# Per-bank waits and signals in the second interaction layer, and another order of GpSimd's lookups

### What does this kernel compute?

```python
e = jnp.stack([tbl_f[ids[:, f]] for f in range(39)], axis=1)      # 1024 x 39 x 16
x1 = relu(einsum('bhd,bmd,shm->bsd', e, e, W1) + b1)              # s = 128
x2 = relu(einsum('bhd,bmd,shm->bsd', x1, e, W2) + b2)             # s = 128, h = 128
h = concatenate([x1.sum(-1), x2.sum(-1), dense_ctx], axis=1)      # 272 columns
h = relu(h @ W_top1 + b_top1)
h = relu(h @ W_top2 + b_top2)
y = h @ W_top3
```

### What does the change do?

TensorE signals each of the two banks of a pair-bank when its three matmuls are done (`s_y_first`, then `s_y`), and before writing a bank it waits only for that bank to be drained. ScalarE takes the four fields of the first bank and then the four of the second, instead of alternating. VectorE keeps alternating; its first operation waits for the first bank and its second for the second. From pair 4 on GpSimd issues two more lookups ahead of `middle_fields`, and none ahead of `last_two` and `whole_sum`.

```diff
+CALM = 4
...
-        def drained(n):
+        def drained(n, sub=1):
             kind, p, j = BANKS[n]
-            if kind == "L":
-                return s_fy, last_count(j)
-            return (s_stt, stt_count(p, j)) if kind == "D" else (s_fy, act_count(p, j))
+            if kind == "D":
+                return s_stt, stt_count(p, j) - (1 - sub)
+            count = last_count(j) if kind == "L" else act_count(p, j)
+            return s_fy, count - (1 - sub) * len(fields(kind, j))
...
+                    calm = p >= CALM
...
+                    look_ahead(2 if calm else 0)
                     if then < PAIRS:
                         middle_fields(then)
...
-                    look_ahead(1)
+                    look_ahead(0 if calm else 1)
                     if then < PAIRS:
                         last_two(then)
-                    look_ahead(1)
+                    look_ahead(0 if calm else 1)
                     if then < PAIRS:
                         whole_sum(then)
... ScalarE, scaled_fields (last_scaled_fields alike)
-                    act.wait_ge(s_y, nth + 1)
-                    for k, m in enumerate(fields("A", j)):
-                        for sub in range(2):
+                    for sub in range(2):
+                        act.wait_ge(s_y if sub else s_y_first, nth + 1)
+                        for k, m in enumerate(fields("A", j)):
                             nc.scalar.activation(fy[:, p % 2, sub, m - MD, :], ...
... VectorE
-                        dve.wait_ge(s_y, nth + 1)
                         for k, m in enumerate(fields("D", j)):
                             for sub in range(2):
+                                if k == 0:
+                                    dve.wait_ge(s_y if sub else s_y_first, nth + 1)
... TensorE, layer2
-                    if nth >= RING:
-                        pe.wait_ge(*drained(nth - RING))
...
                     for sub in range(2):
...
+                        if nth >= RING:
+                            pe.wait_ge(*drained(nth - RING, sub))
                         nc.tensor.matmul(y, x1h[:, t % 2, at], w2h[:, cols], start=True, stop=False)
                         nc.tensor.matmul(y, x1h[:, t % 2, at], w2l[:, cols], start=False, stop=False)
...
                         mm = nc.tensor.matmul(y, x1l[:, t % 2, at], w2h[:, cols], start=False, stop=True)
-                    mm.then_inc(s_y, 1)
+                        mm.then_inc(s_y if sub else s_y_first, 1)
```

More of the change, by code:

```diff
@@ L348, in cin_tower @@
         s_x1l = sem("s_x1l")
+        s_y_first = sem("s_y_first")
         s_y = sem("s_y")
@@ L581, in last_scaled_fields @@
                     act.wait_ge(s_fsum, ADDS_PER_PAIR * p)
-                    act.wait_ge(s_y, nth + 1)
-                    for k, m in enumerate(fields("L", j)):
-                        for sub in range(2):
+                    for sub in range(2):
+                        act.wait_ge(s_y if sub else s_y_first, nth + 1)
+                        for k, m in enumerate(fields("L", j)):
                             nc.scalar.activation(fy[:, (p - 1) % 2, sub, m - MB * D_LAST, :],
```

### Where does the old version spend its time?

One profiled execution on the slowest core, in us unless ns is written; L12 is line 12 of the kernel. 1 busy time (PEld: TensorE's weight loads), 2 busy tenths in 40 slices (PEclk: granted clock), 3 DMA queues, 4 the chain that ended last, 5 costly groups with the idle time before them and its releaser, 6 DMA issues.

```text
span 1191.0 us, 18921 instructions
## 1 busy us (share of the span) xinstructions
PE 1156.7 (97%) x4942; PEld 896.0 (75%) x4942; DVE 1072.7 (90%) x3821; ACT 688.4 (58%) x2167; POOL 898.7 (75%) x930
## 2 busy tenths in 40 slices
PE   5999999999999999999999999999999999999997
PEld 3577777777777777777777777777777777877776
DVE  4578888999999999999999779999999999999976
ACT  3665555656655656665565546566566656666532
POOL 7898988888888888888887777888887455544532
PEclk9999999999999999999999999999999999999998
DMA  6111111111111111111111111111111000000000
GB/s 197 8 7 6 6 7 6 7 6 7 6 7 7 7 6 7 7 6 7 6 7 7 6 7 5 6 7 7 7 6 6 1 1 1 1 1 1 1 1 1
DMA packets 170378, 11.98 MB, mean 10 GB/s; under 512 B 163630, under 2 KB 169262, under 8 KB 170141
## 3 DMA queue, kind: packets, MB, share of 16 engines
q1 hardware_dynamic: 160029, 8.13, 7.7%
q0 software_dynamic: 10240, 2.64, 2.9%
HBM read 8.31 MB, written 0.00 MB: 7 GB/s over the span
## 4 chain that ended last, share of the span: by engine, by line
PE 62%; DVE 15%; ACT 12%; issue 6%; POOL 4%; DMA 0%; POOLq 0%; DVEq 0%; ACTq 0%; SPq 0%
PE ps L931 17%; PE ps L932 15%; PE ps L935 15%; DVE acc L813 14%; ACT fy L574 9%; PE ps L903 3%; PE ps L965 3%; PE ps L885 2%; POOL looked L442 2%; ACT ps L607 1%; ACT zh L606 1%; PE ps L898 1%; PE ps L899 1%; PE ps L901 1%; PE ps L873 1%
## 5 line engine op out<-in xcount | busy, mean ns | idle before, releaser
L813 DVE SCALAR_TENSOR_TENSOR acc<-ps,e,acc 128x128 f32<-128x128 f32 x3186 | 846.9, 344 | 67.4 <-PE ps L935 62.7
L451 POOL TENSOR_TENSOR fy<-fy 128x512 f32<-128x512 f32 (+1 forms) x256 | 402.8, 1573 | 191.9 <-ACT fy L574 183.9
L931 PE MATMUL ps<-w2h,x1h 128*128 128x512 f32 (+1 forms) x1280 | 525.7, 411 | 14.9 <-DVE acc L813 7.5
L932 PE MATMUL ps<-w2l,x1h 128*128 128x512 f32 (+1 forms) x1280 | 495.3, 387 | 0.0
L935 PE MATMUL ps<-w2h,x1l 128*128 128x512 f32 (+1 forms) x1280 | 494.8, 387 | 0.5 <-DVE x1l L760 0.5
L574 ACT ACTIVATE fy<-ps,e 128x128 f32<-128x128 f32 x1536 | 415.9, 388 | 90.2 <-PE ps L935 89.4
L442 POOL DMA_INDIRECT looked<-in_table,rows x320 | 308.6, 964 | 58.1 <-POOL fy L451 24.2
L931 PEld LDWEIGHTS ps<-w2h,x1h 128*128 128x128 f32 x1280 | 240.9, 188 | 116.1 <-DVE acc L813 37.1
L935 PEld LDWEIGHTS ps<-w2h,x1l 128*128 128x128 f32 x1280 | 240.4, 188 | 49.4 <-DVE x1l L760 0.9
L932 PEld LDWEIGHTS ps<-w2l,x1h 128*128 128x128 f32 x1280 | 241.0, 188 | 46.7 <-issue 7.6
L606 ACT ACTIVATE zh<-ps 128x512 fp32r<-128x512 f32 x156 | 96.3, 617 | 229.1 <-PE ps L885 225.1
(11 more groups left out here) (93 smaller groups left out, 666.6 us busy)
## 6 DMA issues: line engine op xcount, KB each, us to landing
e<-looked SPq DMA_DIRECT2D x360, 5.0 KB, 1.9
looked<-in_table,rows POOLq DMA_INDIRECT x320, 2.4
e<-looked SPq DMA_DIRECT2D x120, 4.5 KB, 1.9
w_st<-in_w SPq DMA_DIRECT2D x1, 1728.0 KB, 10.9
wt_sb<-in_wt SPq DMA_DIRECT2D x2, 512.0 KB, 4.4
w_st<-in_w SPq DMA_DIRECT2D x1, 768.0 KB, 6.9
w_sb<-in_w1a SPq DMA_DIRECT2D x1, 448.0 KB, 3.1
w1b_sb<-in_w1b SPq DMA_DIRECT2D x1, 448.0 KB, 3.9
```

Source lines behind the costliest of these rows:

```text
L451: nc.gpsimd.tensor_tensor(out, a, b, ALU.add).then_inc(s_fsum, 1)
L813: nc.vector.scalar_tensor_tensor(acc[:, sub, :] if m < fields("D", last)[-1] else y, y, emb(p, sub, m), acc[:, sub, :] if m else fsum[:, p ...
L931: nc.tensor.matmul(y, x1h[:, t % 2, at], w2h[:, cols], start=True, stop=False)
L932: nc.tensor.matmul(y, x1h[:, t % 2, at], w2l[:, cols], start=False, stop=False)
```

### How long did it take before?

| what | value |
|---|---|
| time of the profiled execution | 1192.83 us |
| its span | 1191.0 us |
| granted TensorE clock, share of full speed | 0.996 |
| busy TensorE (PE) | 1156.7 us, 97% |
| busy VectorE (DVE) | 1072.7 us, 90% |
| busy GpSimd (POOL) | 898.7 us, 75% |
| busy ScalarE (ACT) | 688.4 us, 58% |
| chain that ended last | PE 62%, DVE 15%, ACT 12%, issue 6%, POOL 4% |
| VectorE idle, 100 to 200, 200 to 400, 400 to 600 us | 13.1, 7.8, 8.1 us |
| VectorE idle, 600 to 800, 800 to 900, 900 to 1150 us | 21.3, 4.1, 12.7 us |
| GpSimd's wait for ScalarE, whole span | 192.2 us, 82 times |

### What did the forecast say?

VectorE was taken as the tighter engine, with about 65 us idle; some 23 us, nearly 21.1 us and part of 8.4 us made 50 us, cut to 25 us. Forecast 1168 us, between 1152 and 1185 us.

### What happened to the run time?

The kernel now needs 3.1% less time.

The kernel takes 1156.66 us after the change (median of 8 runs, 1155.35 to 1157.02) against 1193.23 us before: 36.6 us less, a ratio of 0.9694 (95% interval 0.9684 to 0.9705). The profiled execution took 1156.58 us with a span of 1154.8 us; the granted clock was 0.995 (0.996 before), so the clock has no part in it.

What follows compares the result with a forecast made beforehand.

Steps and rivals of the forecast that it cites:

- The hand-overs of ScalarE: TensorE's waits for ScalarE: first bank freed about 1.08 us earlier, covering nearly all of the 21.1 us.
- The hand-overs of VectorE: TensorE's 37.1 us of waits for VectorE: 90 waits lose up to 0.26 us each, some 23 us.
- VectorE then fills up first: From 100 to 1150 us, VectorE's idle time, about 65 us, limits the gain; not all 50 us can be kept.
- 0.4 of its idle time: Share of VectorE's idle time, about 65 us from 100 to 1150 us, taken as won: 25 us.
- The sums of GpSimd: They hold VectorE for only 8.4 us; the final sum, up to two lookups earlier, wins part of that.
- its 50 us: Waits at the hand-offs that the change could remove, for VectorE, ScalarE and GpSimd's sum together, before VectorE's limit.
- The extra waits: VectorE's new waits should be free: runs of 16 operations cross from bank to bank at an even 0.26 us.
- The way in which the time could end slower: Some 450 new VectorE waits cost 0.05 us each, nothing won: 22 us added, 1215 us; slower given 0.05.

### Why was the prediction right, and where a size was off?

**The main cause.** TensorE all but stopped waiting at the hand-overs of PSUM banks. Its recorded waits for a bank that VectorE or ScalarE had yet to drain, 58.2 us before (37.1 and 21.1 us), are 10.5 us after, and the kernel is 36.6 us faster. It took three things at once: hand-overs by single bank with ScalarE, the same with VectorE, and the new order of the lookups. Each alone leaves another wait to end last. The times (the two kernels with one engine alone beside 1192.24 us for the kernel before, the full change beside 1193.23 us):

| | lookups in the old order | lookups in the new order |
|---|---|---|
| pair-banks handed over whole | 1193.28 us | 1185.55 us |
| TensorE's waits by single bank, readers start on both | 1178.93 us | not run |
| readers start by single bank, TensorE waits for both | 1184.51 us | not run |
| by single bank for ScalarE alone | not run | 1175.07 us |
| by single bank for VectorE alone | not run | 1177.47 us |
| all by single bank | 1174.20 us | 1156.66 us |

The banks alone win 19.1 us and the lookups alone 7.7 us; together they win 36.6 us, 9.8 us more than the sum. That these parts need each other is shown by the times. That the shared reason is the ring (whichever hand-over comes last holds TensorE, and through it the others) is read from the waits of each kernel, and the table of estimates below bears it out.

**The direction and the size.** 25 us were forecast, 36.6 us came, inside the range of 1152 to 1185 us; the likeliest time was 11 us too high. Part of this is luck: the hand-overs by single bank, from which nearly all of the 25 us were to come, won 19.1 us by themselves, and the order of the lookups, which was to give a part of 8.4 us, gave the rest.

**The hand-overs of ScalarE: right.** TensorE's 21.1 us of waits for ScalarE were to go almost whole, as the first bank is freed some 1.08 us before the second. They shrank to 0.3 us (53 waits to 1), with the old order of the lookups too, and to 0.5 us where TensorE's waits alone went by single bank.

**The hand-overs of VectorE: the sum right, its cause only in part.** TensorE's 37.1 us of waits for VectorE were to shrink by some 23 us, 90 waits by 0.26 us each, from the single banks alone. They shrank by 26.9 us (90 waits to 33), but not for that reason alone: with all banks handed over singly and the lookups in the old order 30.7 us were left (62 waits), with the new order and whole pair-banks 27.8 us (71 waits), and with TensorE's waits alone by single bank 38.4 us (85 waits). Only single banks and the new order together give 10.2 us. The prediction also left out TensorE's waits for VectorE's final operations (waits of the kernel before, whole span), of which 1.6 us remain:

```profile
PEld ps L931 <- DVE p L840: 9.1, 26, 1.6
```

**"VectorE then fills up first", so that 0.4 of its idle time comes back: mis-sized.** The prediction cut some 50 us of waits to 25 us, as VectorE idled for only some 65 us between 100 and 1150 us and was to give back 0.4 of it; no row gave the 0.4. VectorE's idle time over the whole span, span less busy time, fell from 118.3 to 87.5 us; 31 us of the 36 us of span are that, nearly half of the 65 us, and its busy time shrank by 5 us. From 200 to 600 and from 800 to 900 us, where it was fullest, it idled 19.9 us before and 4.9 us after, so three quarters came back there (kernel after; length, then busy us and instructions of PE, PEld, DVE, ACT, POOL; 400 to 600 us stands with the profile after):

```profile
200.00:400.00 200.00, 199.09 (x894) 163.42 (x893) 197.97 (x707) 126.52 (x399) 177.51 (x185) 1.00 0.13 7
...
800.00:900.00 100.00, 100.00 (x452) 82.64 (x451) 98.98 (x356) 63.70 (x201) 80.23 (x85) 1.00 0.12 6
```

So VectorE did become nearly full there, but it is not what holds the kernel now. In the stretch from 400 to 600 us it still idles 1.8 us, while the chain of work of the kernel after in that stretch is TensorE alone:

```profile
by line: PE ps L941 27.1%; PE ps L942 26.8%; PE ps L945 26.6%; PE ps L908 4.3%; PE ps L909 4.2%; PE ps L911 4.1%; PE ps L895 4.1%; PE ps L883 1.4%; PE ps L952 0.8%; PE ps L902 0.7%
```

Before, VectorE's line 813 had 17.4% of this chain and ScalarE's line 574 10.7%. The two engines were near enough to full that busy shares could not tell which would bind.

**The sums of GpSimd, "for only 8.4 us": the step that was off most.** The prediction read the 8.4 us that VectorE waited for them as the most that the lookups' order could give. That holds only as long as nothing else gets faster. With the banks handed over one by one and the lookups left as they were, VectorE waited 17.0 us for GpSimd's sum, and the order of the lookups was then worth 17.5 us (1174.20 to 1156.66 us), 7.7 us without the banks. The wait had stood behind the others and came forward when they went. Where no lookups are left, from 900 to 1100 us, TensorE issued 900 matmuls with the banks alone, and 895 with the full change.

**TensorE's recorded waits are not its losses.** The prediction summed some 44 us of them (its 50 us hold a part of VectorE's 8.4 us as well) and cut the sum by VectorE's limit. A part of such a wait costs nothing, as the weight load runs ahead of the matmul. In the kernel before (timeline: start us, us, engine, line):

```profile
504.92 0.39 PE L931 MATMUL ps<-w2h,x1h 128*128 128x512 f32 x1
504.92 0.19 PEld L932 LDWEIGHTS ps<-w2l,x1h 128*128 128x128 f32 x1
...
505.14 0.39 PE L932 MATMUL ps<-w2l,x1h 128*128 128x512 f32 x1
...
505.37 0.40 PE L935 MATMUL ps<-w2h,x1l 128*128 128x512 f32 x1
...
505.87 0.19 PEld L931 LDWEIGHTS ps<-w2h,x1h 128*128 128x128 f32 x1 [0.53 <-ACT fy L574]
505.87 0.50 PE L931 MATMUL ps<-w2h,x1h 128*128 128x512 f32 x1
505.98 0.19 PEld L932 LDWEIGHTS ps<-w2l,x1h 128*128 128x128 f32 x1
...
506.21 0.39 PE L932 MATMUL ps<-w2l,x1h 128*128 128x512 f32 x1
```

The weight load waited 0.53 us. At the pace of 0.23 us, the matmul at 506.21 us would have started at 505.37 + 0.46 = 505.83 us, so 0.38 us were lost, 0.15 us less than the record. An estimate from that one wait, for all waits of a bank's first weight load for VectorE's sums and final operations and for ScalarE's fields: 169 waits of 67.3 us in all before (37.1, 9.1 and 21.1 us) lose some 42 us, 37 waits of 12.1 us after some 7 us. The difference of 35 us is close to the 36.2 us that the span lost. The same 0.15 us, taken off every wait of the kernels with a part of the change, gives what each of them gained, to within 1.7 us:

| what was changed | such waits left: us, times | estimated gain, us | span shorter by, us |
|---|---|---|---|
| order of the lookups | 58.5, 150 | 6.0 | 7.6 |
| all by single bank, old order | 32.8, 65 | 18.9 | 19.7 |
| TensorE's waits by single bank, old order | 41.6, 91 | 14.0 | 13.3 |
| readers start by single bank, old order | 52.5, 121 | 7.6 | 8.9 |
| ScalarE alone by single bank, new order | 37.7, 87 | 17.3 | 16.5 |
| VectorE alone by single bank, new order | 42.7, 104 | 14.9 | 15.1 |
| the full change | 12.1, 37 | 35.4 | 36.2 |

So whatever else the parts of the change do, their price is nearly all in these waits.

The Trainium skill ("TensorE: Matmul & The Clock Gate", Step-by-step: what each phase is for) says that a later weight load is pulled ahead of a running matmul while the matmuls keep their order. The trace agrees: the load of the matmul that starts at 505.14 us begins at 504.92 us, together with the matmul before it.

**The extra waits: free, as forecast.** The way in which the time could end slower was that some 450 new waits of VectorE cost 0.05 us each. A run of 16 operations across bank limits takes 4.23 us after and 4.22 us before (timeline of the kernel after):

```profile
483.37 4.23 DVE L823 SCALAR_TENSOR_TENSOR acc<-ps,e,acc 128x128 f32<-128x128 f32 x16
```

What stays open: in the new order, the two lookups ahead of the sums and their absence between the last sums were not tried apart, nor, with the new order, TensorE's waits by single bank without the readers' earlier start, or the reverse. Whether VectorE's remaining wait would go if it emptied one bank after the other, as ScalarE does, was not tried either.

### What carries over to other kernels?

In a ring of buffers between engines that are all nearly full, the total of one wait is what it costs behind the others now, not what removing its cause can give: price the hand-overs together, and ask of each what will be waited for once the rest is gone. A buffer that is written and read in two halves can be released and signalled in two halves at no cost seen here. The reader that empties the half that is wanted first in one go frees it four operations earlier, the one that alternates one operation earlier: with the banks handed over singly and the lookups as they were, TensorE's waits fell from 21.1 to 0.3 us for the first kind, ScalarE, and from 37.1 to 30.7 us for the second, VectorE. That the order of reading makes this difference is argued, as no run changed it alone. Work that only has to be done some time, such as a lookup for a later tile, belongs ahead of a wait and not between the links of a chain that another engine is waiting for.

### What did the runs show of the hardware that was not expected?

Of the 0.38 us that TensorE lost at the wait shown above, only 0.27 us are the late start of the matmul that waited (505.87 instead of 505.60 us). The other 0.11 us come behind it: the next matmul follows 0.34 us later (505.87 to 506.21 us) instead of 0.23 us, and its weight load starts only 0.11 us after the matmul before it (505.98 us) instead of together with it. From 200 to 600 us the records of the kernel before have 36 such gaps of 0.33 to 0.35 us just behind a late matmul, those of the kernel after 3. And one signal more per pair-bank and one wait more per bank left the pace of TensorE as it was: from 200 to 600 us the median from one matmul of 512 columns to the next is 0.23 us in both kernels.
